# A transformer block with routed experts: attention and experts on separate PSUM banks, expert weights stationary, 256 tokens moving

## Chip, cores, metric

The kernel runs on all 8 cores of one Trainium2 chip. Each core takes 512 of the 4096 tokens with all weights, and nothing is exchanged between cores. The metric is the device time in microseconds of the slowest core.

## What is computed

```python
x = L0_attn_x                                   # (4, 1024, 256) f32
x = x + attn(layernorm(x))                      # 16 heads of 16
x = x + ffn(layernorm(x))

def attn(x):
    q, k, v = (x @ W_qkv)...                    # (b, s, 16 heads, 16)
    scores = einsum('bshd,bsHd->bshH', q, k) / 4    # heads against heads, within one token
    return einsum('bshH,bsHd->bshd', softmax(scores), v) @ W_out + b_out

def ffn(x):                                     # 16 experts of width 176, a shared one of 352
    combine = top 4 of 16 sigmoid(x @ gate_w.T), from the best 2 of 4 groups, normalised
    h1, h3 = x @ W1[e].T, x @ W3[e].T
    y = sum over e of (silu(h1) * h3 * combine[:, e]) @ W2[e].T      # every expert, all tokens
    return y + (silu(x @ Ws1.T) * (x @ Ws3.T)) @ Ws2.T
```

Attention mixes the 16 heads of one token, never two tokens. All experts are computed for all tokens; the router's weight is zero where an expert was not chosen. Products are made nearly in f32: each operand is split into a high part that TensorE's f32r form takes and a low rest, and a product is high x high, high x low and low x high.

## The kernel before

A core has four tiles of 128 tokens. Each engine runs a sequence of steps written out by hand, and semaphores tie them. SyncE loads 21152 columns of packed weights in 25 transfers (pieces 0 and 1 are queries and keys, 2 values, 3 the output projection, 4 the router, 5 to 42 the experts). ScalarE copies each piece of 512 columns to w_hi (`split_piece`), and GpSimd, or VectorE for the pieces in LO_ON_VECTOR, subtracts to get w_lo.

Attention of tile t: `n1_transposed`, `n1_hi`, `n1_lo` give the normalised tokens with channels on partitions (nt). `queries_keys` and `values` go to PSUM and are copied out, VectorE transposes them in 32x32 blocks (`qk_transposed`, `v_transposed`), `dots` fills four banks (scores), VectorE does `maximum`, `shift` and `score_transposed`, ScalarE `softmax_exp`, TensorE `attended`, VectorE `divided`, and after `att_transposed`, `att_hi` and `att_lo` comes `projection` and `residual`. Then the second norm (`normalised(1, t)`, `n2_transposed`, `n2_hi`, `n2_lo`) fills xt, and `router`, `router_exp` and `routing` (15 small steps on VectorE) make comb. ScalarE's exponential and silu lie in different tables.

Experts: the 3168 hidden rows (352 shared, then 16 x 176) lie in seven groups of 512 (the last two 384 and 224), and a tick k is one group of one tile, 28 ticks in all. `up(k, 0)` and `up(k, 1)` make h1 and h3 with the tokens stationary (128x128) and 512 columns of weights moving, so tokens are on PSUM's partitions and an expert's router weight is a scalar of each partition. `silu` on ScalarE goes to act_h; `gated` on VectorE multiplies act_h, comb and h3, one instruction for each expert in the group (L651) or without comb for the shared rows (L648). `g_transposed` turns g by 128x128 blocks in TensorE (L942), `g_split` and `g_rest` (L301, L659) split it on the way out of PSUM, and `down` (L960) takes three matmuls of 256 columns for a chunk into y. `finish` adds y to the tile. h1, h3, g, act_h, g_hi and g_lo have two buffers each; h1 and h3 lie in the four banks of scores, so up(0) waits until all four tiles have been shifted. The experts' tile 0 starts while the attention of tiles 1 to 3 ends.

L821 is the line of `product`, which every split product uses: queries and keys go to qps, values to pb, up to scores.

## Time and profile before

| | |
|---|---|
| median of 3 runs | 201.96 us (200.42, 201.96, 269.24) |
| profiled execution | 201.35 us |
| its span, slowest core (2) | 199.5 us (all cores 196.9 to 199.5) |
| granted TensorE clock, mean of a core | 0.914 to 0.966 |
| TensorE instructions | 1264 matmuls, each with a weight load |
| weights read | 11.5 MB, landed by about 41 us |

The span runs from a core's first to its last instruction; the device time is 1.85 us longer. One of the three runs was disturbed (269.24). A matmul's duration in the trace holds its way through the array and overlaps with the next; how far apart matmuls start is read from the chain of waits.

### The profile page before, as it was taken

What the parts mean: (1) busy time and instruction counts of PE and PEld (TensorE: products, weight loads), DVE (VectorE), ACT (ScalarE), POOL (GpSimd) and SP (SyncE); (2) the same over time, 40 slices, a digit from 0 to 9 for tenths busy, and PEclk for the clock granted to TensorE, in tenths of its full rate; (3) what the DMA queues carried; (4) which work ended last, traced back from release to release, by engine and by line L of the source; (5) the groups of instructions that cost most, each with busy time, mean ns of one, the idle gap of its engine ahead of it and who ended that gap; (6) DMA issues with size and microseconds to landing.
All of it is one profiled execution on the core that took longest, in us unless ns stands there. A gap on an engine that the chain in (4) does not pass through costs nothing.

```text
span 199.5 us, 3343 instructions; the slowest of 8 cores (196.9 to 199.5 us)
## 1 busy us (share of the span) xinstructions
PE 159.5 (80%) x1264; PEld 138.2 (69%) x1264; DVE 117.6 (59%) x308; ACT 81.2 (41%) x145; POOL 55.0 (28%) x59
## 2 busy tenths in 40 slices
PE   0363399584039999999599999959999998999994
PEld 0242287473028887998488898838889897889994
DVE  7419999999975885535422546442246626554351
ACT  0537898897054431324421223442122344232220
POOL 8337999999299030000000000000001000000000
PEclk9996559699555799999999999999999999999999
DMA  5999999940000000000000000000000000000000
GB/s 96 199 327 301 297 300 323 319 153 3 0 0 0 0 3 0 0 3 2 0 0 3 0 26 3 0 0 0 0 0 30 2 0 2 3 26 0 3 0 26
DMA packets 4784, 12.22 MB, mean 61 GB/s; under 512 B 640, under 2 KB 1920, under 8 KB 4768
## 3 DMA queue, kind: packets, MB, share of 16 engines
q1 hardware_dynamic: 4720, 11.88, 19.7%
q0 software_dynamic: 48, 0.13, 0.7%
q8 instruction: 10, 0.16, 0.3%
q14 instruction: 6, 0.05, 0.1%
HBM read 11.49 MB, written 0.52 MB: 60 GB/s over the span
## 4 chain that ended last, share of the span: by engine, by line
PE 59%; DVE 20%; issue 10%; DMA 5%; ACT 3%; SPq 2%; DVEq 0%; ACTq 0%
PE scores L821 32%; PE ops L960 15%; PE qps L942 5%; DMA loaded<-weights 5%; DVE work L651 3%; PE pb L821 3%; DVE work L538 2%; DVE top L557 2%; DVE work L569 2%; SPq L212 2%; PE qps L821 1%; PE ops L887 1%; ACT L284 1%; DVE work L562 1%; PE pa L898 1%
## 5 line engine op out<-in xcount | busy, mean ns | idle before, releaser
L821 PE MATMUL scores<-w_hi,xt 128*128 128x512 f32 (+2 forms) x224 | 69.7, 394 | 4.6 <-DVE work L651 3.7
L821 PEld LDWEIGHTS scores<-w_hi,xt 128*128 128x128 f32 x224 | 38.7, 195 | 10.4 <-DVE work L651 5.2
L417 POOL TENSOR_TENSOR w_lo<-loaded,w_hi 128x512 fp32r<-128x512 f32 (+2 forms) x34 | 43.3, 1304 | 6.6 <-ACT w_hi L233 6.6
L651 DVE SCALAR_TENSOR_TENSOR work<-work,comb,scores 128x176 f32<-128x176 f32 (+6 forms) x88 | 25.2, 342 | 29.3 <-PE qps L942 23.5
L821 PE MATMUL scores<-w_lo,xt 128*128 128x512 f32 (+2 forms) x112 | 33.2, 378 | 0.0
L301 ACT ACTIVATE w_hi<-qps 128x512 fp32r<-128x512 f32 (+2 forms) x28 | 15.4, 552 | 42.6 <-PE qps L942 36.3
L423 POOL TENSOR_TENSOR rstd<-var,neg_half 128x1 f32<-128x1 f32 x8 | 5.3, 666 | 90.4 <-DVE var L508 90.4
L294 ACT ACTIVATE work<-scores 128x512 f32<-128x512 f32 (+2 forms) x28 | 15.4, 549 | 34.4 <-PE scores L821 27.6
L960 PE MATMUL ops<-w_hi 128*128 128x256 f32 (+1 forms) x100 | 28.8, 288 | 0.0
L960 PE MATMUL ops<-w_lo,w_hi 128*128 128x256 f32 (+1 forms) x100 | 28.1, 281 | 0.0
L960 PE MATMUL ops<-w_hi,w_lo 128*128 128x256 f32 (+1 forms) x100 | 28.0, 280 | 0.0
L233 ACT ACTIVATE w_hi<-loaded 128x512 fp32r<-128x512 f32 (+3 forms) x43 | 24.3, 607 | 7.8 <-DMA loaded<-weights 7.8
L659 DVE TENSOR_TENSOR w_lo<-qps,w_hi 128x512 fp32r<-128x512 f32 (+2 forms) x28 | 17.6, 628 | 16.4 <-ACT w_hi L301 16.3
L821 PEld LDWEIGHTS scores<-w_lo,xt 128*128 128x128 f32 x112 | 21.2, 196 | 3.8
L960 PEld LDWEIGHTS ops<-w_lo,w_hi 128*128 128x128 f32 (+1 forms) x100 | 18.9, 189 | 0.5
L960 PEld LDWEIGHTS ops<-w_hi 128*128 128x128 f32 (+1 forms) x100 | 18.8, 188 | 0.6
L960 PEld LDWEIGHTS ops<-w_hi,w_lo 128*128 128x128 f32 (+1 forms) x100 | 18.8, 188 | 0.0
L942 PE MATMUL qps<-ident,work 128*128 128x128 f32 (+1 forms) x100 | 15.6, 274 | 3.2 <-DVE w_lo L659 3.2
L942 PEld LDWEIGHTS qps<-ident,work 128*128 128x128 f32 (+1 forms) x100 | 11.9, 140 | 6.0 <-issue 4.2
L473 DVE TENSOR_TENSOR w_lo<-loaded,w_hi 128x512 fp32r<-128x512 f32 (+1 forms) x9 | 8.6, 970 | 6.2 <-ACT w_hi L233 6.2
L821 PE MATMUL qps<-w_hi,nt 128*128 128x512 f32 x16 | 7.7, 577 | 3.8 <-DVE nt L520 3.8
L294 ACT ACT_TABLE_LOAD x5 | 6.4, 1283 | 10.6 <-DVE work L651 10.6
(96 smaller groups left out, 181.0 us busy)
## 6 DMA issues: line engine op xcount, KB each, us to landing
loaded<-weights SPq DMA_DIRECT2D x18, 512.0 KB, 16.8
loaded<-weights SPq DMA_DIRECT2D x4, 256.0 KB, 6.4
out<-xs SPq DMA_DIRECT2D x4, 128.0 KB, 1.7
xs<-x SPq DMA_DIRECT2D x1, 384.0 KB, 9.1
loaded<-weights SPq DMA_DIRECT2D x1, 192.0 KB, 17.0
xs<-x SPq DMA_DIRECT2D x1, 128.0 KB, 2.8
bias<-b_out POOLq DMA_DIRECT2D x1, 128.0 KB, 7.2
loaded<-weights SPq DMA_DIRECT2D x1, 128.0 KB, 20.3
```

The lines of the kernel that those rows point to most:

```text
L212: sp.dma_start(loaded[k][:], weights[:, LOAD_AT[k]:LOAD_AT[k + 1]]).then_inc(load_in[k], 16)
L233: copy(w_hi[:, piece_cols(k)], unsplit(k), ACT.Copy).then_inc(piece_hi, 1)
L294: copy(act_h[k % 2][:, :n], h1[k % 2][:, :n], ACT.Silu).then_inc(silu_done, 1)
L301: copy(g_hi[k % 2][:r, :n], gps[:r, :n], ACT.Copy).then_inc(ghi_done, 1)
L417: tt(w_lo[:, piece_cols(k)], unsplit(k), w_hi[:, piece_cols(k)].bitcast(F32), ALU.subtract).then_inc(piece_lo_p, 1)
L423: tt(rstd[:, i:i + 1], var[:, i:i + 1], neg_half[:], ALU.pow).then_inc(n_rstd[norm], 1)
L473: vec.tensor_tensor(w_lo[:, piece_cols(k)], unsplit(k), w_hi[:, piece_cols(k)].bitcast(F32), ALU.subtract).then_inc(piece_lo_v, 1)
L651: last = vec.scalar_tensor_tensor(g[k % 2][:, c0:c1], act_h[k % 2][:, c0:c1], comb[t][:, e:e + 1], h3[k % 2][:, c0:c1], ALU.mult, ALU.mult)
L659: vec.tensor_tensor(g_lo[k % 2][:r, :n], gps[:r, :n], g_hi[k % 2][:r, :n].bitcast(F32), ALU.subtract).then_inc(glo_done, 1)
L821: last = mm(to, left(lp, k), right(rp, k), start=(n == 0 and k == 0), stop=(n == 2 and k == KD - 1))
L942: last = nc.tensor.transpose(gps[:r, j * P:(j + 1) * P], g[k % 2][:, j * r:(j + 1) * r], ident[:])
L960: last = mm(y[:, :D], gp[k % 2][:r, rows], wp[:r, w], start=(grp == 0 and j == 0 and m == 0), stop=(grp == GROUPS - 1 and j == c - 1 and m ...
```

## The change

Hidden rows become 25 chunks of exactly 128: three shared ones (352 padded to 384), one for the first 128 rows of each expert, and six chunks that each hold 16 further rows of eight experts. A tick is now a group of two chunks (the second group has one) for 256 tokens, that is two tiles: 13 groups x 2 halves = 26 ticks. In `up` the weights of a chunk stand in the array and 256 tokens move, so the hidden rows come out on partitions and g needs no transposing. The router's weight is then no longer a scalar of a partition: it is transposed (`comb_turned`, from a copy split in high and low, `comb_high` and `comb_low`), and `weights_spread` spreads it by a matmul with a matrix of ones and zeros (pick, pick8) to a bank of its own (cb); `weight_rows` multiplies g by it, `gated` by h3, both in place and both a plain tensor_tensor of the whole tick. `down` too has its weights stationary; y comes out with channels on partitions, is copied (`y_out_copy`) and turned once for each half (`y_turned`).

PSUM is parted: two banks for scores, queries, keys and values (`dots` goes in two halves), ops and pa for the rest of attention, and one each for h1, h3, cb and y. The experts thus don't wait for attention to leave its banks. Double buffers go: nt, xn, xm, vg, act_h, g, g_hi and g_lo have one each, and at is nt. `g_rest` runs on GpSimd for ticks 3 to 25. The orders of all engines are rewritten; two tiles are prepared before the first tick, and tiles 2 and 3 go between ticks 0 and 9.

```diff
-
-        scores = ps("scores", 4)
-        h1 = [scores[:, i * BANK:(i + 1) * BANK] for i in range(2)]
-        h3 = [scores[:, (2 + i) * BANK:(3 + i) * BANK] for i in range(2)]
-        qps, ops, pa, pb = ps("qps"), ps("ops"), ps("pa"), ps("pb")
-        gps, y = qps, ops
+
+        y_sb = work[:, 8 * BANK:9 * BANK]
+
+        g, g_hi, g_lo = sb("g", [P, BANK]), sb("g_hi", [P, BANK], F32R), sb("g_lo", [P, BANK], F32R)
+
+
+        scores = ps("scores", 2)
+        qk_bank, v_bank = scores[:, :BANK], scores[:, BANK:]
+        ops, pa = ps("ops"), ps("pa")
+        h1, h3, cb, y = ps("h1"), ps("h3"), ps("cb"), ps("y")
 
         consts, masked, masked_v, bias_in = sem("consts"), sem("masked"), sem("masked_v"), sem("bias_in")
...
             def n1_hi(t):
                 act.wait_ge(n_ps[0], t + 1)
 
-                at_least(act, v_ps, t - 1)
-                copy(nt[t % 2][:, 0], pa[:, :D], ACT.Copy).then_inc(n_hi[0], 1)
+                at_least(act, v_ps, t)
+                at_least(act, proj_ps, t - 1)
+                copy(nt[:, 0], pa[:, :D], ACT.Copy).then_inc(n_hi[0], 1)
...
             def att_hi(t):
                 act.wait_ge(at_ps, t + 1)
+                act.wait_ge(v_ps, min(t + 2, TILES))
                 copy(at[:, 0], pa[:, D:], ACT.Copy).then_inc(at_hi, 1)
...
+            def comb_high(t):
+                act.wait_ge(comb_done, t + 1)
+                at_least(act, comb_ps, t // 2)
+                copy(comb2[t % 2][:, :, 0], comb[:, None, :].broadcast_to([P, 4, E]), ACT.Copy).then_inc(comb_hi, 1)
+
+            def comb_out(half):
+                act.wait_ge(comb_ps, half + 1)
+                copy(combt[half][:], pa[:, D:], ACT.Copy).then_inc(combt_done, 1)
...
             def silu(k):
-                n = GROUP_ROWS[k % GROUPS]
+                n = CHUNKS[k % GROUPS] * N
                 act.wait_ge(h1_ps, k + 1)
 
-                if k < 2:
-                    act.wait_ge(qkt_done, 2 * TILES)
-                    act.wait_ge(vtt_done, TILES)
-                at_least(act, g_done, k - 1)
-                copy(act_h[k % 2][:, :n], h1[k % 2][:, :n], ACT.Silu).then_inc(silu_done, 1)
-
-            def g_split(k):
-                n, r = CHUNKS[k % GROUPS] * P, CHUNK[k % GROUPS]
-                act.wait_ge(gt_ps, k + 1)
-
-                at_least(act, down_done, k - 1)
-                copy(g_hi[k % 2][:r, :n], gps[:r, :n], ACT.Copy).then_inc(ghi_done, 1)
+                wait_rest(act, k)
+                copy(g[:, :n], h1[:, :n], ACT.Silu).then_inc(silu_done, 1)
+
+            def g_high(k):
+                n = CHUNKS[k % GROUPS] * N
+                act.wait_ge(g_done, k + 1)
+
+                at_least(act, down_done, k)
+                copy(g_hi[:, :n], g[:, :n], ACT.Copy).then_inc(ghi_done, 1)
+
+            def y_out_copy(half):
+                act.wait_ge(down_done, (half + 1) * GROUPS)
+                at_least(act, yt_ps, half)
+                act.wait_ge(o_ps, TILES)
+                copy(y_sb, y[:], ACT.Copy).then_inc(y_copied, 1)
...
+            def g_rest(k):
+                n = CHUNKS[k % GROUPS] * N
+                pool.wait_ge(ghi_done, k + 1)
+                at_least(pool, down_done, k)
+                tt(g_lo[:, :n], g[:, :n], g_hi[:, :n].bitcast(F32), ALU.subtract).then_inc(glo_p, 1)
...
+            def weight_rows(k):
+                n = CHUNKS[k % GROUPS] * N
+                dve.wait_ge(silu_done, k + 1)
+                dve.wait_ge(cb_ps, weighted_until(k + 1))
+                vec.tensor_tensor(g[:, :n], g[:, :n], cb[:, :n], ALU.mult).then_inc(weighted, 1)
 
             def gated(k):
-
-                t, grp = divmod(k, GROUPS)
-                n = GROUP_ROWS[grp]
+                n = CHUNKS[k % GROUPS] * N
                 dve.wait_ge(silu_done, k + 1)
+                at_least(dve, weighted, weighted_until(k + 1))
                 dve.wait_ge(h3_ps, k + 1)
-
-                at_least(dve, gt_ps, k - 1)
-                for e, c0, c1 in spans(grp):
-                    if e is None:
-                        last = vec.tensor_tensor(g[k % 2][:, c0:c1], act_h[k % 2][:, c0:c1], h3[k % 2][:, c0:c1], ALU.mult)
-                    else:
-                        dve.wait_ge(comb_done, t + 1)
-                        last = vec.scalar_tensor_tensor(g[k % 2][:, c0:c1], act_h[k % 2][:, c0:c1], comb[t][:, e:e + 1],
-                                                        h3[k % 2][:, c0:c1], ALU.mult, ALU.mult)
-                last.then_inc(g_done, 1)
+                vec.tensor_tensor(g[:, :n], g[:, :n], h3[:, :n], ALU.mult).then_inc(g_done, 1)
 
             def g_rest(k):
-                n, r = CHUNKS[k % GROUPS] * P, CHUNK[k % GROUPS]
-
+                n = CHUNKS[k % GROUPS] * N
                 dve.wait_ge(ghi_done, k + 1)
-                vec.tensor_tensor(g_lo[k % 2][:r, :n], gps[:r, :n], g_hi[k % 2][:r, :n].bitcast(F32),
-                                  ALU.subtract).then_inc(glo_done, 1)
+                at_least(dve, down_done, k)
+                vec.tensor_tensor(g_lo[:, :n], g[:, :n], g_hi[:, :n].bitcast(F32), ALU.subtract).then_inc(glo_v, 1)
 
             def finish(t):
-                dve.wait_ge(down_done, (t + 1) * GROUPS)
-                vec.tensor_tensor(xs[t], y[:, :D], xs[t], ALU.add).then_inc(y_done, 1)
+                dve.wait_ge(yt_ps, t // 2 + 1)
...
             def queries_keys(t):
                 if t == 0:
                     wait_split(pe, PIECES_QK)
                 pe.wait_ge(n_lo[0], t + 1)
 
-                at_least(pe, qk_sb, t)
-                product(qps[:], tokens(nt[t % 2]), weight(AT_QK, 2 * D, 0, 2 * D)).then_inc(qk_ps, 1)
+                at_least(pe, shifted, t)
+                product(qk_bank, tokens(nt), weight(AT_QK, 2 * D, 0, 2 * D)).then_inc(qk_ps, 1)
 
             def values(t):
                 if t == 0:
                     wait_split(pe, PIECES_QKV)
                 pe.wait_ge(n_lo[0], t + 1)
 
-                at_least(pe, v_sb, t)
-                product(pb[:, :D], tokens(nt[t % 2]), weight(AT_V, D, 0, D)).then_inc(v_ps, 1)
+                product(v_bank[:, :D], tokens(nt), weight(AT_V, D, 0, D)).then_inc(v_ps, 1)
 
             def dots(t):
 
+
                 pe.wait_ge(qkt_done, 2 * t + 2)
-
-                at_least(pe, shifted, t)
-                for i in range(4):
-                    for u in range(2):
-                        for j in range(4):
-                            quarter, four = slice(PAD * j, PAD * j + PAD), slice(8 * i + 4 * u, 8 * i + 4 * u + 4)
-                            at = j * BANK + i * ROWS64
-                            last = mm(scores[64 * u:64 * u + 64, at:at + ROWS64], qkvt[quarter, 0, four, :], qkvt[quarter, 1, four, :],
-                                      start=True, stop=True)
-                last.then_inc(score_ps, 1)
+                pe.wait_ge(v_sb, t + 1)
+                for j in (0, 2):
+                    if j:
+                        pe.wait_ge(score_ps, 2 * t + 1)
+                    for i in range(4):
+                        for u in range(2):
+                            for b in range(2):
+                                quarter, four = slice(PAD * (j + b), PAD * (j + b) + PAD), slice(8 * i + 4 * u, 8 * i + 4 * u + 4)
+                                at = b * BANK + (2 * j + i) * ROWS64
+                                last = mm(scores[64 * u:64 * u + 64, at:at + ROWS64], qkvt[quarter, 0, four, :],
+                                          qkvt[quarter, 1, four, :], start=True, stop=True)
+                    last.then_inc(score_ps, 1)
...
+            def comb_turned(half):
+                pe.wait_ge(comb_lo, 2 * half + 2)
+                pe.wait_ge(gate_exp, 2 * half + 2)
+                pe.wait_ge(n_lo[0], TILES)
+                for i in range(2):
+                    last = nc.tensor.transpose(pa[:, D + i * P:D + (i + 1) * P], comb2[i][:].rearrange("p q h e -> p (q h e)").bitcast(F32), ident[:])
+                last.then_inc(comb_ps, 1)
+
+            def weights_spread(k):
+
+                half, grp = divmod(k, GROUPS)
+                pe.wait_ge(combt_done, half + 1)
+                if weighted_until(k) == 0:
+                    pe.wait_ge(picks, 5)
+                at_least(pe, weighted, weighted_until(k))
+                at_least(pe, y_done, 2 * half)
+                for c in range(CHUNKS[grp]):
+                    e, count = experts_of(grp, c)
+                    if count > 1:
+                        pe.wait_ge(picks, 6)
+                    rows = slice(PAD * (e // 2 % 4), PAD * (e // 2 % 4) + PAD) if count == 1 else slice(0, PAD)
+                    to_rows = pick[rows, e // 8 * 2 + e % 2] if count == 1 else pick8[:, 16 * e:16 * e + P]
+                    last = mm(cb[:, c * N:(c + 1) * N], to_rows, combt[half][rows], start=True, stop=True)
+                last.then_inc(cb_ps, 1)
 
             def up(k, third):
 
-                t, grp = divmod(k, GROUPS)
-                n, at = GROUP_ROWS[grp], AT_GROUP[grp] + third * KD * GROUP_ROWS[grp]
+                half, grp = divmod(k, GROUPS)
+                c = CHUNKS[grp]
+                at = AT_GROUP[grp] + third * c * KD * P
                 if grp == 0 and not third:
-                    pe.wait_ge(n_lo[1], t + 1)
+                    pe.wait_ge(n_lo[1], 2 * half + 2)
                 if k < GROUPS:
-                    wait_split(pe, pieces_until(at + KD * n))
-                if k < 2:
-
-                    pe.wait_ge(shifted, TILES)
-
-                at_least(pe, g_done if third else silu_done, k - 1)
-                bank = (h3 if third else h1)[k % 2]
-                product(bank[:, :n], tokens(xt[t]), weight(at, n, 0, n)).then_inc(h3_ps if third else h1_ps, 1)
-
-            def g_transposed(k):
-                c, r = CHUNKS[k % GROUPS], CHUNK[k % GROUPS]
-                pe.wait_ge(g_done, k + 1)
-
-                at_least(pe, glo_done, k)
-                if k == 0:
-                    pe.wait_ge(qk_sb, TILES)
+                    wait_split(pe, pieces_until(at + c * KD * P))
+                at_least(pe, g_done if third else silu_done, k)
+                bank = h3 if third else h1
                 for j in range(c):
-                    last = nc.tensor.transpose(gps[:r, j * P:(j + 1) * P], g[k % 2][:, j * r:(j + 1) * r], ident[:])
-                last.then_inc(gt_ps, 1)
+                    last = product(bank[:, j * N:(j + 1) * N], weight(at + j * KD * P, P, 0, P),
+                                   lambda part, k: xt[half][:, part, k])
+                last.then_inc(h3_ps if third else h1_ps, 1)
 
             def down(k):
 
-                t, grp = divmod(k, GROUPS)
-                c, r = CHUNKS[grp], CHUNK[grp]
+                half, grp = divmod(k, GROUPS)
+                c = CHUNKS[grp]
+                at = AT_GROUP[grp] + 2 * c * KD * P
                 if k < GROUPS:
-                    wait_split(pe, pieces_until(AT_GROUP[grp + 1]))
-                pe.wait_ge(glo_done, k + 1)
+                    wait_split(pe, pieces_until(at + c * D))
+                wait_rest(pe, k + 1)
                 if grp == 0:
-
-                    pe.wait_ge(ao_done, TILES)
-                    at_least(pe, y_done, t)
+                    at_least(pe, y_copied, half)
                 for j in range(c):
-                    w = slice(AT_GROUP[grp + 1] - (c - j) * D, AT_GROUP[grp + 1] - (c - j - 1) * D)
-                    rows = slice(j * P, (j + 1) * P)
-                    for m, (gp, wp) in enumerate(((g_hi, w_hi), (g_hi, w_lo), (g_lo, w_hi))):
-                        last = mm(y[:, :D], gp[k % 2][:r, rows], wp[:r, w], start=(grp == 0 and j == 0 and m == 0),
-                                  stop=(grp == GROUPS - 1 and j == c - 1 and m == 2), skip_group_check=True)
+                    for m, (wp, gp) in enumerate(((w_hi, g_hi), (w_lo, g_hi), (w_hi, g_lo))):
+                        for dh in range(KD):
+
+                            w = slice(at + j * D + dh * P, at + j * D + (dh + 1) * P)
+                            last = mm(y[:, dh * N:(dh + 1) * N], wp[:, w], gp[:, j * N:(j + 1) * N], start=(grp == 0 and j == m == dh == 0),
+                                      stop=(grp == GROUPS - 1 and j == c - 1 and m == 2), skip_group_check=True)
                 last.then_inc(down_done, 1)
+
+            def y_turned(half):
+                pe.wait_ge(y_copied, half + 1)
+                pe.wait_ge(weighted, weighted_until((half + 1) * GROUPS))
+                for i in range(2):
+                    for dh in range(KD):
+                        last = nc.tensor.transpose(cb[:, i * D + dh * P:i * D + (dh + 1) * P], y_sb[:, dh * N + i * P:dh * N + (i + 1) * P],
+                                                   ident[:])
+                last.then_inc(yt_ps, 1)
```

The middle of TensorE's new order, and the steady part of it:

```python
n2_transposed(1); router(1); up(0, 0); up(0, 1); n1_transposed(3); up(1, 0); v_grouped(2)
queries_keys(3); comb_turned(0); up(1, 1); down(0); up(2, 0); values(3); up(2, 1)
weights_spread(2); dots(3); attended(2); down(1); up(3, 0); up(3, 1); att_transposed(2)
weights_spread(3); down(2); projection(2); up(4, 0); v_grouped(3); up(4, 1)
weights_spread(4); down(3); attended(3); n2_transposed(2); up(5, 0); router(2); up(5, 1)
...
up(20, 0); up(20, 1); weights_spread(20); down(19)
```

VectorE's and ScalarE's around the first ticks:

```python
# VectorE
n2_lo(1); score_transposed(2); v_transposed(2); routing(1); n1_lo(3); gated(0); comb_low(1)
g_rest(0); gated(1); qk_transposed(3); g_rest(1); v_transposed(3); weight_rows(2); gated(2)
maximum(3); divided(2); g_rest(2); shift(3); score_transposed(3); weight_rows(3); att_lo(2)
# ScalarE
n2_hi(1); split_piece(42); picks_out(); router_exp(1); silu(0); n1_hi(3); softmax_exp(2)
comb_high(1); values_grouped(2); g_high(0); comb_out(0); queries_keys_out(3); silu(1); g_high(1)
```

Weights are packed in 30 transfers of 21280 columns, 43 pieces as before; LO_ON_VECTOR becomes {1, 3, 19}.

## Rows read from the trace of the kernel before

**Rows 1.** The profile's page: span, and busy time by engine.
```profile
span 199.5 us, 3343 instructions; the slowest of 8 cores (196.9 to 199.5 us)
...
PE 159.5 (80%) x1264; PEld 138.2 (69%) x1264; DVE 117.6 (59%) x308; ACT 81.2 (41%) x145; POOL 55.0 (28%) x59
```

**Rows 2.** Windows of 10 us: length, busy PE, PEld, DVE, ACT, POOL, clock, DMA.
```profile
50.00:60.00 10.00, 1.71 (x4) 1.12 (x5) 8.80 (x12) 2.72 (x3) 6.30 (x6) 0.52 0.00 0
...
90.00:100.00 10.00, 7.75 (x44) 6.25 (x44) 4.79 (x27) 4.43 (x6) 0.00 (x0) 1.00 0.00 1
...
180.00:190.00 10.00, 10.00 (x71) 9.34 (x70) 3.52 (x11) 2.18 (x4) 0.00 (x0) 1.00 0.01 2
```

**Rows 3.** Chain of waits in order of time: start us, us, what.
```profile
14.26 0.64 ACT w_hi L233
...
24.47 2.93 PE qps L821 x6
...
58.98 2.93 PE scores L821 x6
...
77.22 1.08 PE ops L887 x32
...
95.81 0.19 DVE comb L636
...
182.56 0.44 PE qps L942 x4
183.00 1.42 PE ops L960 x12
184.42 1.39 PE scores L821 x6
...
196.92 0.42 DVE xs L664
```

**Rows 4.** Groups by line and shape: busy us, mean ns, idle before.
```profile
L417 POOL TENSOR_TENSOR w_lo<-loaded,w_hi 128x512 fp32r<-128x512 f32 x32 | 41.6, 1332 | 6.6 <-ACT w_hi L233 6.6
...
L659 DVE TENSOR_TENSOR w_lo<-qps,w_hi 128x512 fp32r<-128x512 f32 x20 | 13.7, 684 | 10.5 <-ACT w_hi L301 10.4
L294 ACT ACTIVATE work<-scores 128x512 f32<-128x512 f32 x20 | 12.0, 599 | 27.6 <-PE scores L821 25.6 <-DVE work L651 2.0
...
L538 DVE STREAM_TRANSPOSE work<-work 128x512 f32<-128x512 f32 x8 | 7.7, 1040 | 0.0
...
L294 ACT ACT_TABLE_LOAD x5 | 6.4, 1283 | 10.6 <-DVE work L651 10.6
...
L569 DVE STREAM_TRANSPOSE work<-work 128x1024 f32<-128x1024 f32 x4 | 4.9, 1233 | 0.0
L562 DVE TENSOR_TENSOR work<-scores,top 128x1024 f32<-128x1024 f32 x4 | 4.8, 1210 | 0.0
L557 DVE TENSOR_REDUCE top<-scores 128x16 f32<-128x1024 f32 x4 | 4.8, 1189 | 0.0
```

**Rows 5.** Timelines by engine: start us, us, instruction, idle before it.
```profile
14.80 0.58 ACT L247 ACTIVATE work<-qps 128x512 f32<-128x512 f32 x1
...
17.84 1.28 PE L867 MATMUL scores<-work 32*64 32x64 f32 x64 [4.50 <-DVE work L538]
...
22.67 1.26 POOL L417 TENSOR_TENSOR w_lo<-loaded,w_hi 128x512 fp32r<-128x512 f32 x1
...
29.27 20.13 POOL L417 TENSOR_TENSOR w_lo<-loaded,w_hi 128x512 fp32r<-128x512 f32 x16
...
31.70 0.42 DVE L580 TENSOR_TENSOR att<-ao,rden 128x256 f32<-128x256 f32 x1
...
45.97 3.70 DVE L580 TENSOR_TENSOR att<-ao,rden 128x256 f32<-128x256 f32 x1
...
73.59 1.01 POOL L417 TENSOR_TENSOR w_lo<-loaded,w_hi 128x384 fp32r<-128x384 f32 x1
...
92.85 0.17 DVE L600 TENSOR_SCALAR sig<-sig 128x16 f32<-128x16 f32 x1 [1.88 <-ACT sig L284]
```

More of the change, by code:

```diff
@@ L42, with experts_of, weighted_until @@
 PAD = 32
[L46 to L65 removed]
+N, HALVES = 2 * P, TILES // 2
+SH_CHUNKS, REST_CHUNKS = 3, E * (I - P) // P
+CHUNKS = [2, 1] + [2] * ((E + REST_CHUNKS) // 2)
+GROUPS, SH_GROUPS = len(CHUNKS), 2
+TICKS = HALVES * GROUPS
+def experts_of(grp, c):
+    chunk = 2 * (grp - SH_GROUPS) + c
+    return (chunk, 1) if chunk < E else (8 * ((chunk - E) // 3), 8)
+def weighted_until(k):
+    return sum(i % GROUPS >= SH_GROUPS for i in range(k))
 AT_QK = 0
@@ L205, in wait_split, with wait_rest, of_tile, two @@
             at_least(eng, piece_lo_p, until - on_vector)
+        def wait_rest(eng, until):
+            on_pool = sum(k in REST_ON_POOL for k in range(until))
+            at_least(eng, glo_v, until - on_pool)
+            at_least(eng, glo_p, on_pool)
+        def of_tile(of, part, t):
+            return of[t // 2][:, part, :, (t % 2) * P:(t % 2 + 1) * P]
+        def two(of):
+            return of.rearrange("p (k n) -> p k n", n=P)
         block = ctx.enter_context(nc.Block())
@@ L971, in _ @@
             n1_transposed(1)
+            attended(0)
             queries_keys(1)
+            values(1)
+            att_transposed(0)
+            dots(1)
+            projection(0)
+            v_grouped(1)
+            n2_transposed(0)
+            router(0)
+            attended(1)
             n1_transposed(2)
-            values(1)
-            attended(0)
-            dots(1)
             queries_keys(2)
+            values(2)
+            att_transposed(1)
+            projection(1)
+            dots(2)
@@ L978, in _ @@
+            n2_transposed(1)
+            router(1)
+            up(0, 0)
+            up(0, 1)
             n1_transposed(3)
-            values(2)
-            v_grouped(1)
-            dots(2)
+            up(1, 0)
+            v_grouped(2)
             queries_keys(3)
-            att_transposed(0)
+            comb_turned(0)
+            up(1, 1)
+            down(0)
+            up(2, 0)
             values(3)
-            attended(1)
+            up(2, 1)
+            weights_spread(2)
             dots(3)
-            projection(0)
```

677 lines of the change are left out of this document (337 added, 340 removed).

## The prediction, made before the changed kernel was timed

> **What bounds the kernel now.** I read the page's busy line first: TensorE is busy 80% of the span, VectorE 59%, ScalarE 41%, GpSimd 28% [rows 1]. Such a share averages over stages, so the stretches of 10 us come next [rows 2]. From 50 to 60 us TensorE has 1.7 us of work and half its clock, while VectorE is busy 8.8 us; from 180 to 190 us TensorE is never idle, at full clock; from 90 to 100 us it again has a hole of 2.2 us. The chain of waits in order of time names the stages [rows 3]. The first product of the experts starts at 58.98, the last addition at 196.92. So there are two kernels: attention until 59.0, in which VectorE's transposes, maxima and subtractions run one behind the other, and experts, 137.9 us, in which TensorE's matmuls follow each other.
>
> A matmul's duration in the trace is not its price, since they overlap; the chain gives the spacing [rows 3]: six of 512 columns take 1.39 us, twelve of 256 take 1.42 us (118.3 ns each), four transposes 0.44 us, 32 matmuls of attended 1.08 us. The experts of one tile are then 3168 rows x 12 matmuls: 38016 columns at 1.39/3072 us = 17.2 us, 75 down matmuls = 8.87 us, 25 transposes = 2.75 us, 28.8 us in all, 115.3 us for four tiles. The attention, norm and router work that TensorE still has after 59.0 is about 8.7 us. 137.9 - 115.3 - 8.7 leaves 13.9 us of idle time and cold clock: this is what a better order could win. It sits mostly where a routing stands in the way: the exponential ends at 92.8, fifteen small operations take VectorE from 92.85 to 96.0, and ScalarE loads a table of 1.28 us before and after it [rows 3, 4, 5].
>
> **What the change takes and adds on TensorE.** Removed: 100 transposes of g, 11.0 us. Up keeps its columns (50 chunks x 12 x 256 = 153600 against 152064), but as 600 matmuls of 256 columns; down keeps 300 of them. Added: 44 matmuls that spread the router weights over partitions, 4 transposes of the combined weights, 8 of y. The one unknown is whether matmuls with the weights standing and 256 tokens moving are spaced as before. The row nearest is the down product, 118.3 ns at 256 columns, against 115.8 ns per 256 columns in the 512 form [rows 3]; I take 118.3, and 115.8 and 125 as ends (2 us less, 6 us more over 944 matmuls). The sum: (900 + 44) x 118.3 = 111.7 us, plus 12 transposes 1.3 us. So the transposes' 11 us do not come off: 5.2 us go into spreading, the rest mostly into the padded chunk and the narrower form. TensorE's share falls by 115.3 - 113.0 = 2.3 us only.
>
> Beside it, the Trainium skill's page "TensorE: Matmul & The Clock Gate", section "Back-to-back issue gap", puts the gap at columns / 2.4 plus 2.5 ns, 109 ns for 256 columns; an estimate by it would be 944 x 109 = 103 us, and 512 columns would cost 216 ns where the row has 232. The row decides here.
>
> **The loop of one tick.** A tick (two chunks, 38 matmuls) costs TensorE 38 x 118.3 = 4.50 us. g, g_hi, g_lo, h1, h3 and the spread weights have one buffer each now, so everything else is a ring: silu (0.60) reads h1, weight_rows and gated (one PSUM operand each, 512 wide, 0.684 each), g_high (0.60 to 0.63), g_rest, on GpSimd from tick 3 on (1.26), and only then the next silu [rows 4, 5]. Sum 3.9 us, with four hops of 0.03 to 0.08 us about 4.1. Laid against TensorE's order up, up, spread, down of the tick before, the ring has 0.4 us of slack. So TensorE stays the bound when nothing else is on ScalarE or VectorE, and the ring is the bound as soon as something is. The multiplication by 512 columns on VectorE rises to two per tick, hidden by TensorE; without that cover each costs 0.7 us.
>
> **The attention stage, walked** with VectorE as the spine. The durations are 1.04 per 512-column transpose, 1.19 maximum, 1.21 subtraction, 1.23 for the score transpose [rows 4]; TensorE cold until the experts run: 2.93 us for queries and keys, 1.28 for the dots, plus 0.3 for their new halves [rows 3, 5]. The copy of the first queries starts at 14.80 behind the piece that landed for 14.26 [rows 3, 5]; in the new order it stands ahead of that piece, at about 13.3. The first score transpose then ends at 21.1. But tiles now follow each other: one xn, one nt (which is also at), and only two banks of scores, so queries_keys(t) waits for shift(t-1). I get queries_keys(1) done at 27.4, shift(1) at 35.3, n2_lo(0) at 37.9, n1_lo(2) at 42.9, routing(0) from there to 46.6, maximum(2) at 53.3, n2_lo(1) at 56.0, router(1) done and up(0,0) started at 56.8. Two tiles are ready then instead of one, but the attention of the other two is not done. Add 1.5 us for holds: VectorE's operations with two SBUF operands stretch while GpSimd splits weights. Dividing the attention took 0.42 us at 31.70 and 3.70 us at 45.97, inside 16 back-to-back splits of 20.13 us on GpSimd [rows 5]. Bounds: 0 and 4 us. The experts start at 58.3, in place of 59.0.
>
> The page "GPSIMD Engine Reference" of the Trainium skill, section "Specifications", states that the two engines share their SBUF interfaces, with contention for VectorE instructions that have two SBUF inputs or run in a two-port mode. The trace agrees, with 3.70 us against 0.42 us. By that rule gated and weight_rows, with one operand in PSUM, are not held by g_rest.
>
> GpSimd's splits come out later: it now has 40 of the 43 pieces (34 before), and stands behind add_bias and the deviations at four places. I get 73 to 76 us for the last piece, against 74.6 [rows 5]; up(7,0), the first that could need such pieces, comes at about 105. Costed at nothing, with 30 us to spare.
>
> **Ticks 0 to 9**, where tiles 2 and 3 go through. TensorE's extra work there: 10.8 us (n1, queries, values, dots, two attended, groupings, projections, n2, routers). The holes I find by following the order: up(1,1) behind n1_lo(3), which stands behind routing(1), 2.5 us; up(2,0) behind silu(1), which needs a table load after the exponential, 0.8; down(2) and up(4,0) behind projection(2) and att_lo(2), 2.3; two routings with two table loads each in ticks 5 to 8, 2.5. Together 8.1 us.
>
> **The end.** Before, the last matmul is followed by one addition and the store, 2.6 us from 196.92 [rows 3]. Now down(25) waits for its own ring with nothing left to cover it. Counted from the start of a tick, g_rest of the tick before ends at 3.1 at the latest and the tick's own one 4.0 later, at 7.1, where TensorE is ready at 4.5: 2.6 us. Then come the copy of y 0.6, its four transposes (0.44, in the TensorE sum), two additions 0.8, the store 2.2 and the pipeline's delays, 3.9 us together.
>
> **Sum.** 58.3 + (111.7 + 1.3 + 10.8 = 123.8) + 8.1 + 2.6 + 3.9 = 196.7 us of span, against 199.5. The profiled execution took 201.35, 1.85 more than its span; so 198.6, and with the 0.6 us by which that execution lies under the median of the runs, 199.2 us.
>
> **Rivals.**
> - The order wins more: the new ring leaves TensorE without holes in ticks 0 to 9, and the exponentials meet no stall. For it: two tiles are ready, so 26 ticks of work are at hand to fill with. Against it: a single buffer each. It gives 199.2 - 6 = 193 us.
> - The ring becomes the bound (the slower side). Its place is g -> g_rest -> silu; it decides from 4.50 us per tick. For it: GpSimd's subtraction averages 1.33 us in the trace, not 1.26, and the slack is 0.4 us. Against it: 4.50 is itself a wait-free sum. With 1.33, a copy of 0.63 and hops of 0.15 the ring is 4.7, and 4.9 with one more step in it; at 4.9 us per tick, 22 full ticks add 0.4 x 22 = 9 us: 208 us.
> - Attention comes out late: the serial chain of tiles meets three holds of 3.3 us rather than 1.5 in all, and the experts start at 66. It gives 199.2 + 8 = 207 us. Before, all four tiles were past their dots at that point.
> - The change does nothing in sum: the moved work costs what the transposes did, 201 to 203 us.
>
> **How the numbers follow.** 2%, 4.0 us, is about what a measurement of this kernel can tell from no change. My forecast case has 0.50, with its own range 195 to 203, which straddles the bound of 197.9: 0.20 faster, 0.30 same. The first rival has 0.18, all faster. The ring and the late attention have 0.13 and 0.11, of which 0.02 lies within 2%. No change in sum has 0.08. That makes faster 0.38, same 0.40, slower 0.22. The range reaches from the first rival to the ring: 191.5 to 208.
>
> **What would show it.** The windows of 10 us past 125 us should have TensorE without idle time, full ticks spaced 4.5 us, and silu waiting for the matmuls or for GpSimd with slack; were silu's release by GpSimd followed by TensorE waiting for ScalarE or VectorE, the ring is the bound. Products should be spaced 118 ns. The first up should start at 56 to 60 us. The last g_rest should be followed by a hole of about 2.6 us ahead of the last down. Any start of the experts past 62, or ticks of 4.8 us and more, makes the forecast wrong.

## The result, and the profile after

| | before | after |
|---|---|---|
| median, same chip | 202.12 us | 208.72 us (208.65 to 208.88) |
| ratio, 95% interval | | 1.0355 (1.0319 to 1.0391) |
| span of the profiled execution | 199.5 us | 207.0 us (cores 203.9 to 207.0) |
| first `up` starts, slowest core | 58.98 us | 59.67 us |

The changed kernel is slower by 3.5%. 199.2 us was forecast, in a range that ended at 208.0. The page first, answering [rows 1]:

```profile
span 207.0 us, 3818 instructions; the slowest of 8 cores (203.9 to 207.0 us)
...
PE 171.0 (83%) x1484; PEld 156.2 (75%) x1484; DVE 106.0 (51%) x238; ACT 88.0 (42%) x154; POOL 89.1 (43%) x87
```

TensorE's busy time went up by 11.5 us, where the forecast had its work fall by 2.3. The windows of 10 us (length, busy PE, PEld, DVE, ACT, POOL, clock, DMA) say where, against [rows 2]:

```profile
50.00:60.00 10.00, 5.45 (x79) 4.47 (x80) 8.60 (x14) 7.03 (x14) 8.06 (x8) 0.63 0.01 2
...
90.00:100.00 10.00, 9.32 (x94) 8.39 (x94) 4.76 (x8) 5.07 (x8) 1.30 (x1) 1.00 0.01 2
...
180.00:190.00 10.00, 10.00 (x80) 9.46 (x79) 2.75 (x4) 2.46 (x4) 2.57 (x3) 1.00 0.00 1
```

The middle stage has lost most of its hole (9.32 busy for 7.75). The late stage is busy throughout at full clock, as before, yet a matmul now takes 10.00/80 = 125 ns of it, where the forecast has 118.3. A full busy share cannot show whether products follow at the expected distance; the chain of waits can (start us, us, what; [rows 3] before):

```profile
62.70 1.36 DVE gsel L677
...
64.08 1.22 DVE epick L679
...
119.21 0.43 PE cb L1002 x2
119.63 1.62 PE h L879 x12
...
121.47 1.41 PE y L1036 x12
...
140.41 1.41 PE y L1036 x12
...
159.61 2.84 PE h L879 x24
...
164.49 2.84 PE h L879 x24
167.32 0.43 PE cb L1002 x2
167.75 1.60 PE y L1036 x12
...
199.44 1.31 POOLq L99
...
200.88 1.67 PE y L1036 x12
```

`up` is as forecast: 24 matmuls in 2.84 us, 118.3 ns each. `weights_spread` (cb) takes 0.43 us for its two matmuls, not 0.24. The twelve matmuls of `down` behind it take 1.60 us, but 1.41 where no spread stands ahead of them (140.41, 121.47); and twelve of `up` behind a spread take 1.62 too (119.63). A spread thus costs 0.19 us itself and 0.19 us in whatever follows. A full tick is 164.49 - 159.61 = 4.88 us, where 38 x 118.3 ns are 4.50. 22 ticks have a spread: 22 x 0.38 = 8.4 us.

The timeline of one such place (start us, us, engine, instruction, in brackets the idle time before it and what ended it):

```profile
161.82 0.60 ACT L326 ACTIVATE g<-h 128x512 f32<-128x512 f32 x1 [1.48 <-POOL g_lo L476]
...
162.05 0.40 PE L879 MATMUL h<-xt,w_lo 128*128 128x256 f32 x2
162.37 0.29 PEld L1002 LDWEIGHTS cb<-combt,pick 32*128 32x128 f32 x2
162.37 0.50 PE L1002 MATMUL cb<-combt,pick 32*128 32x256 f32 x2
...
162.80 0.30 PEld L1036 LDWEIGHTS y<-g_hi,w_hi 128*128 128x128 f32 x2
162.80 0.51 PE L1036 MATMUL y<-g_hi,w_hi 128*128 128x256 f32 x2
162.98 0.69 DVE L709 TENSOR_TENSOR g<-g,cb 128x512 f32<-128x512 f32 x1 [3.42 <-PE cb L1002]
163.03 0.31 PEld L1036 LDWEIGHTS y<-g_hi,w_lo 128*128 128x128 f32 x2
163.15 0.40 PE L1036 MATMUL y<-g_hi,w_lo 128*128 128x256 f32 x2
```

In the last pair the weights' load starts 0.12 us ahead of its matmul, inside the matmul before. Where 128 rows of the array give way to 32 (162.37) and 32 to 128 (162.80), load and matmul start together. Start to start, the single matmuls of this place are 0.21 us (last `up` to first spread), 0.22 (first to second spread), 0.21 (to the first of `down`) and 0.23 us (to its second) apart, and 0.12 on either side: each change of rows costs 0.2 us, one half at the change and one half a matmul later. The silu line shows the ring (silu, `weight_rows`, `gated`, `g_high`, `g_rest`, next silu): ScalarE waited 1.48 us for GpSimd, but VectorE's `weight_rows` then waited for the spread, so the ring waited for TensorE, and TensorE for nobody.

### The profile page after: what moved, and what is told of

It is laid out like the page before. It is cut to its first block, busy times and chain, and to the rows that moved or that the text cites. A ratio compares the mean times of both kernels' runs of the same rounds, so it can differ in the third digit from the quotient of the medians.

```text
span 207.0 us, 3818 instructions; the slowest of 8 cores (203.9 to 207.0 us)
## 1 busy us (share of the span) xinstructions
PE 171.0 (83%) x1484; PEld 156.2 (75%) x1484; DVE 106.0 (51%) x238; ACT 88.0 (42%) x154; POOL 89.1 (43%) x87
## 4 chain that ended last, share of the span: by engine, by line
PE 71%; DVE 15%; DMA 4%; ACT 3%; issue 3%; SPq 1%; POOLq 1%; DVEq 0%
PE h L879 31%; PE y L1036 19%; PE scores L879 5%; PE cb L1002 5%; DMA loaded<-weights 4%; PE scores L928 4%; PE ops L949 3%; PE pa L879 3%; DVE work L607 3%; ACT pick L312 1%; DVE att L642 1%; DVE work L625 1%; DVE xm L584 1%; PE pa L890 1%; DVE gsel L677 1%
## 5 line engine op out<-in xcount | busy, mean ns | idle before, releaser
L476 POOL TENSOR_TENSOR g_lo<-g,g_hi 128x512 fp32r<-128x512 f32 (+1 forms) x23 | 29.1, 1265 | 92.3 <-ACT g_hi L333 92.3
L879 PE MATMUL h<-xt,w_hi 128*128 128x256 f32 x400 | 66.3, 289 | 0.0
L879 PEld LDWEIGHTS h<-xt,w_hi 128*128 128x128 f32 x400 | 56.0, 194 | 0.1
L879 PE MATMUL h<-xt,w_lo 128*128 128x256 f32 x200 | 40.6, 285 | 0.0
L879 PEld LDWEIGHTS h<-xt,w_lo 128*128 128x128 f32 x200 | 31.5, 193 | 0.0
L244 ACT ACTIVATE w_hi<-loaded 128x512 fp32r<-128x512 f32 (+2 forms) x43 | 23.6, 608 | 5.8 <-DMA loaded<-weights 5.6
L1036 PE MATMUL y<-g_hi,w_hi 128*128 128x256 f32 x100 | 22.8, 310 | 2.5 <-POOL g_lo L476 2.2
L716 DVE TENSOR_TENSOR g<-g,h 128x512 f32<-128x512 f32 (+1 forms) x26 | 17.3, 667 | 7.5 <-PE h L879 3.0
L1036 PE MATMUL y<-g_hi,w_lo 128*128 128x256 f32 x100 | 20.2, 284 | 0.0
L1036 PE MATMUL y<-g_lo,w_hi 128*128 128x256 f32 x100 | 20.0, 282 | 0.0
```

Of the source, the lines that this page charges most:

```text
L244: copy(w_hi[:, piece_cols(k)], unsplit(k), ACT.Copy).then_inc(piece_hi, 1)
L476: tt(g_lo[:, :n], g[:, :n], g_hi[:, :n].bitcast(F32), ALU.subtract).then_inc(glo_p, 1)
L716: vec.tensor_tensor(g[:, :n], g[:, :n], h3[:, :n], ALU.mult).then_inc(g_done, 1)
L879: last = mm(to, left(lp, k), right(rp, k), start=(n == 0 and k == 0), stop=(n == 2 and k == KD - 1))
L1036: last = mm(y[:, dh * N:(dh + 1) * N], wp[:, w], gp[:, j * N:(j + 1) * N], start=(grp == 0 and j == m == dh == 0), stop=(grp == GROUPS - 1 ...
```

## Experiments

Two theories stood first. In one the 44 spreads and their neighbours are what was mis-sized, and taking their cost away gives 8.4 us back (A in the expectations). In the other the single-buffer ring sets the tick (C). By B it is the place of the spread, another bank or a wait, and not its number of rows. None of the first expectations reckoned with the ring and the routings being next in line behind TensorE, so that part of a saving does not come back. The stages of all kernels, as means over the eight cores of each profiled execution, from the starts of the matmuls in the timelines ("gap": from the start of the last matmul ahead of the last `down` to the start of that `down`, 0.12 being none; for the three kernels with another order of ticks, ticks count by place):

| kernel | up(0) starts | up(0) to up(10) | up(10) to end | gap | median us | ratio (95%) |
|---|---|---|---|---|---|---|
| after | 58.3 | 62.6 | 84.6 | 2.48 | 208.72 | 1.0355 (1.0319, 1.0391) |
| rows128_raw | 59.0 | 62.0 | 80.4 | 2.59 | 204.85 | 1.0135 (1.0085, 1.0185) |
| rows64_raw | 58.5 | 62.5 | 84.3 | 2.49 | 208.93 | 1.0341 (1.0289, 1.0393) |
| no_spread | 58.6 | 61.5 | 77.2 | 2.84 | 201.60 | 0.9983 (0.9950, 1.0016) |
| spread_twice | 58.9 | 63.9 | 88.5 | 2.48 | 214.86 | 1.0623 (1.0561, 1.0685) |
| picks_late | 58.5 | 62.0 | 84.8 | 2.48 | 209.81 | 1.0388 (1.0312, 1.0463) |
| rows128 | 59.4 | 61.6 | 79.9 | 2.59 | 204.40 | 1.0139 (1.0093, 1.0186) |
| rows128_rest_dve | 58.3 | 62.0 | 77.9 | 1.89 | 202.42 | 1.0032 (0.9993, 1.0072) |
| rows128_shared_last | 59.1 | 61.8 | 77.7 | 1.30 | 201.81 | 1.0011 (0.9978, 1.0043) |
| routings_moved | 59.7 | 61.1 | 84.9 | 2.48 | 208.76 | 1.0379 (1.0340, 1.0418) |
| combined | 58.9 | 60.2 | 78.4 | 1.30 | 200.93 | 0.9978 (0.9945, 1.0010) |
| combined_early | 58.5 | 64.6 | 78.4 | 1.30 | 205.06 | 1.0192 (1.0153, 1.0230) |

Ratios are against the kernel before, on the same chip. rows128_raw, rows64_raw and no_spread leave the picking of weights out and compute other values; the rest compute what the changed kernel does.

### The spread over all 128 rows, and over 64

```diff
-                    rows = slice(PAD * (e // 2 % 4), ...) if count == 1 else slice(0, PAD)
-                    to_rows = pick[rows, e // 8 * 2 + e % 2] if count == 1 else pick8[...]
+                    rows = slice(0, 128)        # rows64_raw: slice(0, 64)
+                    to_rows = pick[rows, e // 8 * 2 + e % 2]
```

> The changed kernel with one thing altered: each spread matmul uses all 128 rows of pick and combt in place of a quarter of 32. (It adds up four experts' weights instead of taking one, so what is left out is the picking; the number of matmuls, columns, banks and waits stay.) Theory A, switching the array between matmuls of 128 rows and of 32 rows costs: the two spreads fall from 0.43 to about 0.24 us, the down behind them from 1.61 to 1.42, a full tick from 4.88 to 4.50, and the whole by 22 x 0.38 = 8.4 us, to about 200.3. Theory B, the place costs (another PSUM bank, a semaphore wait between groups): nothing moves, 208.7 us. Theory C, the ring through GpSimd sets the tick: the spreads get cheaper but the tick stays 4.88.

> As the run with 128 rows, but with rows 0 to 63 of pick and combt (again the picking is left out). Theory A in its strict form (anything but the whole array pays): tick 4.88, 208.7 us, as with 32 rows. In a graded form (the cost goes with the rows that change): between 4.50 and 4.88, about 204 us. Theory B: 208.7 us.

The chain of waits with 128 rows:

```profile
161.86 2.86 PE h L879 x24
164.72 0.24 PE cb L1002 x2
164.96 1.41 PE y L1036 x12
```

and with 64 rows:

```profile
163.34 0.43 PE cb L1002 x2
163.76 1.61 PE y L1036 x12
```

With 128 rows both extra costs are gone (4.51 us per tick) and the load is again 0.11 us early, as this kernel's timeline has it:

```profile
159.93 0.31 PEld L1002 LDWEIGHTS cb<-combt,pick 128*128 128x128 f32 x2
...
160.04 0.40 PE L1002 MATMUL cb<-combt,pick 128*128 128x256 f32 x2
```

64 rows cost exactly what 32 do. So it is the change of the number of rows, and TensorE's spacing, neither the place (B) nor the ring (C): the ring here is whole and lets a tick of 4.51 us pass. In total only 3.9 of the 8.4 us came back, 204.85 for the 200.3 expected. From up(10) on it is 4.2 of 14 x 0.37 = 5.2, and the missing 1.0 lies at the end: behind the hole before the last `down`, the granted clock had fallen to the lower of its two levels (1.2 GHz), and these twelve matmuls were 187 to 219 ns apart on seven of the eight cores (2.55 us on the slowest, for 1.67), where the profiled execution of the changed kernel has that on one core. Ahead of up(10) it is 0.6 of some 3, and the starts lie 0.7 us later. The chain ahead of up(10) no longer runs through TensorE:

```profile
106.40 0.67 DVE g L709
...
108.03 0.64 ACT g_hi L333
108.74 1.30 POOL g_lo L476
110.14 0.61 ACT g L326
...
112.92 1.28 ACT L297
```

VectorE's multiplications stand behind a routing, the next silu behind the ring, and the exponential of the next router behind a table load (112.92).

### No spread, and every spread twice

```diff
 # no_spread: only the first expert group's weights are spread, weight_rows takes that bank
+                    if grp != SH_GROUPS:
+                        return
-                dve.wait_ge(cb_ps, weighted_until(k + 1))
+                dve.wait_ge(cb_ps, k // GROUPS + 1)
 # spread_twice
-                    last = mm(cb[...], to_rows, combt[half][rows], start=True, stop=True)
+                    for _ in range(2):
+                        last = mm(cb[...], to_rows, combt[half][rows], start=True, stop=True)
```

> The changed kernel with the spreads only in the first weighted tick of each half; the other ticks multiply by what stands in the bank, so 20 of 22 pairs of spread matmuls and their waits are left out. Theory A: a full tick falls from 4.88 to 38 - 2 = 36 matmuls x 118.3 ns = 4.26, so 20 x 0.62 = 12.4 us less, 196.3 us. Theory B (each spread costs its own 0.24 us and the rest of the tick is long for another reason): 20 x 0.24 = 4.8 us less, 203.9. Theory C (ring of 4.9 us): little change, 207 to 208.

> The changed kernel with each spread matmul issued twice in a row, so four of 32 rows one behind the other in place of two; values are those of the reference. Theory A (the cost lies in the two switches of row count): the two added ones cost their 0.24 us, tick 5.12, 22 x 0.24 = 5.2 us more, 213.9 us. Theory A2 (every matmul of 32 rows costs 0.21 us wherever it stands): tick 5.31, 9.4 us more, 218.1. Theory B: 0.24 us, 213.9. Theory C: less than 2 us more.

Chain of waits without:

```profile
160.03 2.84 PE h L879 x24
162.87 1.40 PE y L1038 x12
```

with the starts of two silus in a row (timeline):

```profile
162.58 0.60 ACT L326 ACTIVATE g<-h 128x512 f32<-128x512 f32 x1 [1.49 <-POOL g_lo L476]
...
166.83 0.60 ACT L326 ACTIVATE g<-h 128x512 f32<-128x512 f32 x1 [1.48 <-POOL g_lo L476]
```

and with every one doubled:

```profile
165.79 0.66 PE cb L1003 x4
166.45 1.61 PE y L1037 x12
```

Two more 32-row matmuls cost 0.23 us, the normal spacing, so it is not each 32-row matmul that pays (A2): the 0.38 is paid once for the pair of switches, with two matmuls between them or four. The whole is 6.1 us slower where 5.2 was expected.

Without the spread a tick is 4.25 us, 0.63 less than in the changed kernel, and the late stage gains 7.4 of 13 x 0.63 = 8.2 us (tick 15 keeps its spread). Here each step of the ring starts right behind the one before, `weight_rows` no longer waits for TensorE, and silus lie 166.83 - 162.58 = 4.25 us apart. So this is the ring's own length: 0.63 us of slack in a tick of 4.88, 0.26 in one of 4.51, none here. The early stage gains 1.1 us, and the total is that of the kernel before, 5.3 us above what was expected: ahead of up(10) TensorE is no longer the only bound.

### The same at full rows with the right weights, and an order for the picks

rows128 keeps the picking: sixteen pick blocks of 128 rows, twelve of them in the weights' space of queries and keys once that is free, each waited for where first used. picks_late has that later order alone, with 32 rows.

```diff
-                rows = slice(PAD * j, PAD * j + PAD)                # rows128
+                to = pick[:] if j == 0 else later[j - 1].rearrange("p (e n) -> p e n", n=P)
-            picks_out()                                             # both
+            picks_out(0)          # ahead of router_exp(1)
+            picks_out(1)          # and picks_out(2, 3): behind later steps of ScalarE
-                if weighted_until(k) == 0:
-                    pe.wait_ge(picks, 5)
+                if half == 0 and grp - SH_GROUPS < 4:               # picks_late
+                    pe.wait_ge(picks, 2 + grp - SH_GROUPS)
```

> The changed kernel with three of the four copies that fill pick moved from ahead of router_exp(1) to behind values_out(3) on ScalarE. The chain of waits goes through these copies ahead of the second routing. Theory D, they delay routing(1), n1_lo(3) and so queries_keys(3) by 3 x 0.63 = 1.9 us and nothing takes that back: 208.7 - 1.9 = 206.8. Theory E, what is won there is lost in the ring of ticks 6 to 9 (routings, table loads), as 2.4 of the 3.0 us were that the cheap spreads won in ticks 2 to 9: 208.2.

> Spreads over all 128 rows with the reference's values: pick holds one column block for each expert (zeros in the other rows), 12 of the 16 blocks lie where the query and key weights were and are written late, so the copies ahead of router_exp(1) are one instead of four. Theory A with D: 204.85 (the run with 128 rows) - 1.9 = 203.0. Theory A with E: 204.3.

picks_late won nothing in the whole, 209.81 us for the 206.8 (D) or 208.2 (E) expected: 0.6 us less to up(10), 0.2 more behind it, and the core that set the profiled execution's time began at 62.1. rows128 confirms rows128_raw with the picking kept, at 204.4 us for the 204.3 of A with E, 4.3 us below the changed kernel and still 1.4% above the one before.

### The hole before the last `down`

```diff
 # rows128_rest_dve: ticks 10 to 25 have g_rest on VectorE, behind their gated
-REST_ON_POOL = {3, 4, ..., 23}
+REST_ON_POOL = {3, 4, 5, 6, 7, 8, 9}
 # rows128_shared_last: the second half's two shared groups come last
+GROUP_OF = list(range(GROUPS)) + list(range(SH_GROUPS, GROUPS)) + [0, 1]
```

> The kernel with 128 rows and the reference's values, with g_rest on VectorE from tick 10 on in place of GpSimd (0.69 us for 1.27). If TensorE bounds the tick, ticks stay 4.51 and only the hole ahead of the last down shrinks by 0.6: 202.4 with D. If the ring through GpSimd bounds it, ticks 10 to 25 shrink by up to 0.26 us each, 4 us in all: 199.

> The kernel with 128 rows, with the second half's groups in the order 2 to 12, 0, 1: the last tick has one chunk and no router weight, and the g_rest of ticks 24 and 25 is on VectorE; y is turned into the ops bank. The ring of the last tick is then 0.38 + 0.42 + 0.38 + 0.42 + hops, 1.8 us for 4.1, and TensorE's hole ahead of the last down falls from 2.4 to about 0.5 us: 1.9 us less than rows128, about 201.1. Should the hole come from something else (the wait itself), nothing moves: 203.0.

Chains of waits at the end, of rows128:

```profile
194.87 2.66 PE y L1040 x12
```

of rows128_rest_dve:

```profile
192.97 0.70 DVE g_lo L710
...
193.71 1.70 PE y L1040 x12
```

and of rows128_shared_last:

```profile
191.31 1.70 PE y L1042 x12
193.10 0.43 ACT g_hi L338
193.55 0.44 DVE g_lo L727
194.03 0.99 PE y L1042 x6
```

The rest costs 0.70 us on VectorE against 1.30 on GpSimd, so the gap shrinks from 2.59 to 1.89; full ticks stay at 4.51, so GpSimd was not setting them. The stage falls by more, from 79.9 to 77.9: 0.5 us comes from ticks 12 to 14, 0.2 from those up to 23, and 0.6 from the end, where the clock adds to the hole. In rows128 the granted clock of the slowest core was 0.53 between 195 and 198 us, and its last twelve matmuls took 2.66 us; three of its cores had that in the profiled execution, and none of rows128_rest_dve had. The median came out at 202.42 for 202.4 expected, by luck: 2.0 us were won from 204.4, where 0.6 from 203.0 was expected.

With a one-chunk shared tick last, which has no weighting, the gap is halved, from 2.59 to 1.30 us, and all eight cores run the last `down` at full clock, for 2.6 us in the median. About 0.5 us of hole was expected and 1.2 is left: g_hi has one buffer, so the copy of tick 25 starts at 193.10, when `down` of tick 24 has read it, and the rest follows.

### The routings

```diff
 # VectorE: each routing one place later, its comb_low and TensorE's comb_turned(1) with it
-            routing(2, *range(15))
             weight_rows(7) ... gated(7)
+            routing(2, *range(15))
 # combined_early, on top: routing(1) in two parts, comb_high(1) behind them
-            routing(1, *range(15))
+            routing(1, *range(7))
+            routing(1, *range(7, 15))      # two steps later
```

> The changed kernel (spreads of 32 rows) with only the order altered: routing(2) and routing(3) on VectorE go behind gated(6) and gated(8) instead of ahead of att_lo(3) and weight_rows(8), and the turning of their weights comes two ticks later. Theory F, the holes of ticks 5 to 9 are the ring g, g_rest, silu, weight_rows standing behind a routing: about 1 us for each of the two, so 208.7 - 2 = 206.7. Rival: the table loads on ScalarE set them and VectorE's order is hidden: 208.7.

> Spreads of 128 rows, g_rest on VectorE from tick 10, the shared groups last in the second half, and the two routings moved. Theories A and F with the hole at the end: rows128 204.4 - 2.6 (shared groups last) - 0.5 (g_rest of ticks 13 to 15) - 2.5 (routings, which count in full when TensorE's tick is 4.5) = 198.8 us. If the routings are hidden: 201.3.

> The combined kernel with routing(1) cut in two, so that n1_lo(3) and gated(0) no longer wait for its steps that GpSimd's splits hold for 1.2 to 1.35 us each. TensorE's hole ahead of queries_keys(3), 2.6 us in the changed kernel, shrinks by about 2; up(2,0) still waits for silu(1) and g_rest(0), so about 1 us is won in all: 197.8. If all of it is taken back there: 198.8, as combined.

routings_moved is inconclusive in the whole, 208.76 us for 206.7 expected: 1.5 us less to up(10), but its cores began 1.4 us later in that execution, and the median did not move. What all its cores show is 0.8 us less in ticks 5 and 6, 0.2 less in 7 to 9 and 0.2 more in 10 and 11. combined (rows128, shared last, rest on VectorE, routings moved) is 7.8 us faster than the changed kernel; against the one before, its interval includes no change. 198.8 was expected, 200.93 came. The routings gave about 1 us for 2.5 (1.6 less in ticks 5 and 6 than in rows128, 0.6 more in 10 and 11, which is why up(10) to end is 78.4 and not 77.7), and the rest on VectorE from tick 12 on gave nothing beside the order with the shared groups last.

combined_early is 4 us worse where 1 us was to be won: 3.6 us of it between up(0) and up(2), 16.2 us for 12.6, and 0.8 in ticks 2 to 4. The timeline of its slowest core (0):

```profile
70.20 0.26 ACT L307 ACTIVATE comb<-comb 128x64 fp32r<-128x64 f32 x1
...
71.36 1.77 DVE L713 TENSOR_TENSOR g_lo<-g,g_hi 128x512 fp32r<-128x512 f32 x1
...
73.21 1.28 ACT L331 ACT_TABLE_LOAD   x1 [2.75 <-DVE g_lo L713]
74.50 0.38 ACT L331 ACTIVATE g<-h 128x256 f32<-128x256 f32 x1
```

In combined the same silu starts at 71.42 on that core, which began up(0) 0.6 us earlier. The copy of the combined weights waits for the second part of the routing, and what the ring needs next, `g_rest(0)` (71.36), is queued behind that part and `comb_low` on VectorE: silu's table load waits 2.75 us for it.

## Why the prediction was wrong, point by point

- **Start of the experts.** Forecast 58.3; eight cores gave 57.0 to 59.7, 58.3 on average. The step holds, also where it put the last of GpSimd's splits (73 to 76; it ended at 74.4). Three serial holds of 3.3 us, the late-attention rival, did not come.
- **118.3 ns for a matmul with its weights standing.** Right for the products at full clock: 2.84 us per 24 in `up`, 1.41 per 12 in `down` where no spread precedes. The bounds of 115.8 and 125 ns were not needed.
- **The step that failed:** "(900 + 44) x 118.3 = 111.7 us". It priced 44 matmuls over 32 rows as if they were any others, 0.24 us per tick. They measured 0.62: 0.43 themselves, and 0.19 in the twelve behind them. 22 x 0.38 = 8.4 us, the largest part of the 10.3 us by which the span (207.0) exceeds the sum (196.7). Taking the switch away at the same count (rows128_raw) shows the price, tick by tick. With it the change asks more of TensorE, not less: 13.6 us of spreads for 11.0 of transposes, so the whole balance of 2.3 us turns into about -6.1.
- **Ticks 0 to 9.** By its terms the forecast has 60.3 us from up(0) to up(10): 346 matmuls at 118.3 ns, four transposes, 10.8 of other work, 8.1 of holes. 62.6 came on average. Eight spreads at 0.38 make 3.0 of that. A second term stood at nothing: the sum prices every product at full clock, but the granted clock of the slowest core (last figure but two of the windows below) was 0.53 between 59.6 and 63.0 us, and 0.71 between 68 and 72, behind a hole of 2.6 us. Matmuls of the experts spaced 213 ns for 118 cost 2.2 to 3.2 us on the eight cores, 3.0 on average. So holes and other work together were put about 3.7 us too high, which hid these costs. The kind of the holes was right: no_spread, rows128_raw and the routings' move show that ring, table loads and routings take over here as soon as TensorE is relieved.

```profile
60.00:70.00 10.00, 7.42 (x45) 6.87 (x44) 8.33 (x26) 7.21 (x12) 10.00 (x9) 0.84 0.00 0
70.00:80.00 10.00, 9.91 (x148) 9.44 (x146) 6.57 (x9) 3.83 (x7) 4.38 (x4) 0.85 0.01 2
```

- **The end.** Gap 2.48 - 0.12 = 2.4 for 2.6. The mechanism named is right, copy and rest with nothing to cover them; but `g_high(25)` also waits until `down(24)` has read g_hi, and that is what leaves 1.2 us of the hole in rows128_shared_last. Not foreseen was that the clock can fall in the hole, up to 1.1 us more for the last `down`. The tail took 4.7 us from the start of the last matmul on the slowest core, where 3.9, 0.44 for the transposes and 0.12 for that matmul make 4.5.
- **Where the 10.3 us lie,** on the slowest core: 1.4 in the start (59.67 for 58.3), 2.7 in ticks 0 to 9, 5.8 from up(10) to the last `down` (14 x 0.38 = 5.3 of it spreads), 0.3 behind it.
- **The ring as bound.** The forecast named a tick of 4.8 us and more as what would refute it, and tied that to this rival; the tick is 4.88, but for another cause. Silu waits for GpSimd, but TensorE does not wait in these ticks, and 4.51 and 4.25 pass through the same ring. Its length was put at about 4.1 us and is 4.25. The rival's 208 us lies near the result by coincidence.
- **Slack and gain.** Removing a cost returned 3.9 of 8.4, and 7.1 of 20 x 0.63 = 12.6, us. More than half of the rest is lost ahead of up(10), to the ring and the routings, and about 1 us of the first at the end, to the clock: a predicted saving holds only as far as the next bound.

The page "TensorE: Matmul & The Clock Gate" of the Trainium skill, section "The mechanism", states that a weight load overlaps with matmuls under way only when its group of rows differs. The same section has a load pulled ahead when its rows do not conflict with those in use, or when it goes to the background weight buffer. Loads among 128-row matmuls, whose rows are the same, start 0.12 us early here, against the first sentence; the loads at a change, where 32 of the 128 rows in use are loaded or the other way round, do not. The measurement decides. Why the change costs 0.2 us no run shows.

## What to carry to other kernels

Give every matmul in a dense stream the same number of rows, padding the contraction with zeros where there is room: here a pair of narrower ones between full ones took 0.62 us for 0.24. When one bound is relieved, read what the ring behind it takes: with single buffers it was 0.26 us behind a tick of 4.51. Put the step with the shortest chain last, where nothing covers it; a hole there can cost the clock of what follows too.

## What the runs showed of the hardware

- Going from 128 to 32 or 64 rows of the array cost 0.19 us and going back 0.19 us (cb 0.43 against 0.24; next twelve 1.61 against 1.41). It did not differ between 32 and 64, nor between two and four matmuls in between.
- After a hole of 2.6 us before the last `down`, its twelve matmuls took 2.66 us at a granted clock of 0.53 on the slowest core of rows128, and 1.70 on that of rows128_rest_dve, where the hole is 1.89.
- Some small VectorE steps with SBUF operands took far longer while GpSimd split weights: gsel 1.36 us and epick 1.22 us, against 0.18 and 0.17 in the chain of rows128_raw at 115.7 us. Others in the same routing did not (0.19 for the maximum at 65.34). `gated(0)`, with one operand in PSUM, ran wholly beside the splits and kept its 0.67 us, on all eight cores:

```profile
54.06 20.32 POOL L457 TENSOR_TENSOR w_lo<-loaded,w_hi 128x512 fp32r<-128x512 f32 x16
...
68.00 0.67 DVE L716 TENSOR_TENSOR g<-g,h 128x512 f32<-128x512 f32 x1
```

- Whether g_rest would hold `weight_rows` or `gated` these runs do not show: the ring sets one behind the other, and on no core of the changed kernel do they overlap. `weight_rows` waits for the spread (the group by line):

```profile
L709 DVE TENSOR_TENSOR g<-g,cb 128x512 f32<-128x512 f32 x22 | 15.1, 686 | 55.5 <-PE cb L1002 48.3
```
